# Second edge stage of a two-layer graph network on one core: the order of the matmuls in a group of edges, and the layout of the edge attributes

**Profile.** One profiled execution on the slowest core, in us unless ns is written; L12 is line 12 of the kernel. 1 busy time (PEld: TensorE's weight loads), 2 busy tenths in 40 slices (PEclk: granted clock), 3 DMA queues, 4 the chain that ended last, 5 costly groups with the idle time before them and its releaser, 6 DMA issues. The chain is left out here.

```text
span 4457.3 us, 78133 instructions
## 1 busy us (share of the span) xinstructions
PE 3423.4 (77%) x22728; PEld 2495.1 (56%) x22728; DVE 2256.9 (51%) x6165; ACT 1460.1 (33%) x4662; POOL 1828.4 (41%) x1962
## 2 busy tenths in 40 slices
PE   6577777776777688799777887877787877778679
PEld 4456666665666566688634444444444444446668
DVE  5454554545555477566534444444444444455732
ACT  5122222222222136233223333343333333323612
POOL 3555555555555421111244434444444444442134
PEclk9777788778787799899877778787877778778889
DMA  6322323232333356332322222222222222233611
GB/s 191 105 80 78 82 77 82 79 80 78 81 79 83 83 139 184 100 90 83 89 70 66 67 61 68 63 64 68 66 64 66 66 66 64 67 81 92 181 39 49
DMA packets 330288, 375.91 MB, mean 84 GB/s; under 512 B 179374, under 2 KB 236790, under 8 KB 329946
## 3 DMA queue, kind: packets, MB, share of 16 engines
q0 software_dynamic: 89712, 230.26, 18.7%
q1 hardware_dynamic: 238666, 140.84, 12.2%
q10 hardware_dynamic: 1696, 2.62, 0.2%
HBM read 310.75 MB, written 62.84 MB: 84 GB/s over the span
## 5 line engine op out<-in xcount | busy, mean ns | idle before, releaser
L1971 POOL DMA_INDIRECT e_rows<-tab,e_ix x804 | 762.0, 948 | 1029.7 <-ACT e_ix L2016 825.4
L581 POOL DMA_INDIRECT e_rows<-tab,e_ix x805 | 763.0, 948 | 686.4 <-ACT e_ix L689 458.9
L982 PE MATMUL e_pU<-e_ohp,e_rows 128*128 128x128 f32 x3340 | 574.0, 328 | 166.8 <-issue 158.8
L2221 PE MATMUL e_pU<-e_msg,e_oh 128*32 128x128 f32 (+1 forms) x6672 | 522.7, 334 | 222.6 <-issue 217.3
L982 PEld LDWEIGHTS e_pU<-e_ohp,e_rows 128*128 128x128 f32 x3340 | 527.3, 240 | 210.7 <-issue 205.4
L2151 DVE TENSOR_TENSOR e_msg<-e_pW,e_rows 128x256 f32<-128x256 f32 x417 | 176.6, 424 | 906.0 <-remote 614.0
L2221 PEld LDWEIGHTS e_pU<-e_msg,e_oh 128*32 128x32 f32 x6672 | 282.8, 119 | 442.9 <-issue 386.3
L2207 PE MATMUL e_pW<-e_w,e_hT 64*128 64x256 f32 x1668 | 386.3, 502 | 59.4 <-DVE e_msg L2153 26.7
L2153 DVE TENSOR_TENSOR e_msg<-e_pW,e_rows 128x384 f32<-128x384 f32 x834 | 422.2, 548 | 0.0
L695 ACT CAST e_ohT<-e_pT 64x640 bf16<-64x640 f32 x167 | 114.6, 686 | 936.8 <-remote 627.9
L2036 ACT COPY e_us<-e_pU 96x512 f32<-96x512 f32 x139 | 80.9, 582 | 747.7 <-PE e_pU L2221 401.1
(11 more groups left out here) (453 smaller groups left out, 5941.4 us busy)
## 6 DMA issues: line engine op xcount, KB each, us to landing
e_rows<-tab,e_ix POOLq DMA_INDIRECT x1609
xnT<-f_xnT SPq DMA_DIRECT2D x25, 250.0 KB, 3.1
e_xk<-xnT SPq DMA_DIRECT2D x25, 250.0 KB
xnT<-b_xT SPq DMA_DIRECT2D x25, 250.0 KB, 2.9
m_xnT<-xnT SPq DMA_DIRECT2D x25, 250.0 KB
xnT<-m_xT SPq DMA_DIRECT2D x25, 250.0 KB, 2.7
ffn_norm<-xnT SPq DMA_DIRECT2D x25, 250.0 KB
tab<-f_hrow SPq DMA_DIRECT2D x25, 227.5 KB
```

What stands on the lines that cost most here:

```text
L581: nc.gpsimd.indirect_dma_start(out=rows[:, s, j, :], out_offset=None, in_=env["tab0"], in_offset=bass.IndirectOffsetOnAxis(ap=at[:, j:j + ...
L982: nc.tensor.matmul(pU[:, s % 2, 2 * W * k:2 * W * (k + 1)], rows[:, s, j, 128 * k:128 * k + 128], ohp[:, s % 3, j, 2 * k:2 * k + 2, :], st ...
L1971: nc.gpsimd.indirect_dma_start(out=rows[:, r % PER, j, :], out_offset=None, in_=env["tab1"], in_offset=bass.IndirectOffsetOnAxis(ap=at[:, ...
L2221: last = nc.tensor.matmul(u8[:, 0:8:2, :] if c == 0 else u8[:, 1:2 + 2 * c:2 * c, :], oh[:, r % 2, ST * i + j, c, :], m[:, 0:4, :] if c == ...
```

**Timings so far.**

| what | before |
|---|---|
| median of three runs | 4465.97 us |
| profiled execution: its own time | 4459.36 us |
| profiled execution: span | 4457.3 us |
| mean granted TensorE clock | 0.816 |
| TensorE matmul busy | 3423.4 us (77%) |
| TensorE weight load busy | 2495.1 us (56%) |
| VectorE busy | 2256.9 us (51%) |
| GpSimd busy | 1828.4 us (41%) |
| ScalarE busy | 1460.1 us (33%) |
| first and last weight product of the second edge stage (L2207) | 2218.8 and 4070.2 us |

**Task.**

```python
h = silu(edge_scalars @ fc_w1 * (1.0 / sqrt(NES))) * SILU_NORM     # NES = 8 scalars, 64 hidden
w = h @ fc_w2 * (1.0 / sqrt(FCN))                                  # 256 weights for each edge
w_a, w_b, w_c, w_d = (w[:, :MUL], w[:, MUL:2 * MUL], w[:, 2 * MUL:3 * MUL], w[:, 3 * MUL:])
xg0, xg1 = y0[edge_src], y1[edge_src]                              # the gathered rows
ea0, ea1 = edge_attr[:, :1], edge_attr[:, 1:4]
mid0 = w_a * xg0 * ea0
mid1 = w_b * einsum('euc,ec->eu', xg1, ea1) * INV_SQRT3
mid2 = (w_c * xg0)[:, :, None] * ea1[:, None, :]
mid3 = (w_d * ea0)[:, :, None] * xg1
agg = segment_sum(concatenate([mid0, mid1, mid2, mid3]), edge_dst, num_segments=n)
```

**Patch.** The host lays `edge_attr_8` out as 139 blocks of 48 rows (six tiles by eight scalars) of 128 edges, and `edge_attr_4` as 139 blocks of 128 rows of 24 numbers. SyncE loads the 48 rows straight into `esT`, now five buffers deep; the transpose on TensorE, its copy on ScalarE, their semaphores and the tile `es` are gone. On TensorE a group now runs: the weight products of pairs 0, 2 and 1, both halves of the sums of the group before, the first product of the group after, then `flip` and the rest as before. VectorE takes the pairs in the same order 0, 2, 1. `squares` is divided into `kept` and `squares`, which are called one after the other. The rest is the same.

```diff
-        es = sb("es", [P, PER, T1, 8])
         ea = sb("ea", [P, PER, T1, 4])
-        esT = sb("esT", [8 * T1, 2, P])
+        esT = sb("esT", [8 * T1, PER, P])
...
                         if lo >= PER:
-                            sp.wait_ge(s_T, g - PER + 1)
+                            sp.wait_ge(s_F, g - PER + 1)
                             sp.wait_ge(s_oh, g - PER + 1)
-                        e8, e4 = (es_t, ea_t) if lo == GROUPS1 - 1 else (es_v[g], ea_v[g])
-                        sp.dma_start(es[:, s, :, :].rearrange("p (s j) f -> p s (j f)", j=ST), e8).then_inc(s_es[s], 16)
-                        sp.dma_start(ea[:, s, :, :].rearrange("p (s j) f -> p s (j f)", j=ST), e4).then_inc(s_es[s], 16)
+                        sp.dma_start(esT[:, s, :], a["edge_attr_8"][g]).then_inc(s_es[s], 16)
+                        sp.dma_start(ea[:, s, :, :].rearrange("p t f -> p (t f)"), a["edge_attr_4"][g])\
+                          .then_inc(s_es[s], 16)
...
-                    def attributes(g, s, lo):
-                        if lo >= 2:
-                            hold(act, s_F, g - 1)
-                        hold(act, s_T, g + 1)
-                        nc.scalar.copy(esT[:, s % 2, :], pT).then_inc(s_esT, 1)
...
-                        for i in range(PAIRS):
+                        for done, i in ((2, 0), (2, 2), (3, 1)):
                             if lo >= 1:
-                                bases.append(base_of(g - 1, i))
+                                bases.append(base_of(g - 1, len(bases)))
                             js = slice(2 * i, 2 * i + 2)
-                            v.wait_ge(s_W, g * PAIRS + i + 1)
+                            v.wait_ge(s_W, g * PAIRS + done)
...
-                    def front(g, s, lo, c):
-                        if lo >= 1:
-                            pe.wait_ge(s_h, g)
+                    def first(s, c):
                         hold(pe, s_es[s], (c + 1) * 32)
-                        nc.tensor.transpose(pT, es[:, s, :, :].rearrange("p j f -> p (j f)"), ident[:, :])\
-                          .then_inc(s_T, 1)
-
-                    def first(g, r):
-                        hold(pe, s_esT, g + 1)
                         for i in range(PAIRS):
-                            last = nc.tensor.matmul(pH[:, P * i:P * (i + 1)], w1[:, i, :], esT[:, r % 2, :],
+                            last = nc.tensor.matmul(pH[:, P * i:P * (i + 1)], w1[:, i, :], esT[:, s, :],
...
                         if i == 0:
                             pe.wait_ge(s_h, g + 1)
                             if lo >= 1:
-                                pe.wait_ge(s_msg, g * PAIRS)
+                                pe.wait_ge(s_msg, g * PAIRS - 1)
                         elif i == 1:
                             pe.wait_ge(s_oh, g + 1)
-                        else:
-                            pe.wait_ge(s_msg, g * PAIRS + 1)
+                            if lo >= 1:
+                                pe.wait_ge(s_msg, g * PAIRS)
...
-                        second(g, r, lo, 0)
+                        for i in (0, 2, 1):
+                            second(g, r, lo, i)
+                        if lo >= 1:
+                            for j in range(ST):
+                                sums(g - 1, r + 1, lo - 1, j)
                         if hi <= GROUPS1 - 2:
-                            front(g + 1, (q + 1) % PER, lo + 1, c + (1 if q == PER - 1 else 0))
-                        if lo >= 1:
-                            sums(g - 1, r + 1, lo - 1, 0)
-                        second(g, r, lo, 1)
-                        if lo >= 1:
-                            sums(g - 1, r + 1, lo - 1, 1)
-                        if hi <= GROUPS1 - 2:
-                            first(g + 1, r + 1)
-                        second(g, r, lo, 2)
+                            first((q + 1) % PER, c + (1 if q == PER - 1 else 0))
                         if lo >= 1:
                             flip(g - 1)
...
+def attributes_laid_out(rows, turned):
+
+    import numpy as np
+    groups = np.concatenate([rows[0:FULL1 * GE1].reshape(FULL1, SUB, P, ST, -1),
+                             rows[E - GE1:E].reshape(1, SUB, P, ST, -1)])
+    order = (0, 1, 3, 4, 2) if turned else (0, 2, 1, 3, 4)
+    return groups.transpose(order).reshape((GROUPS1, -1, P) if turned else (GROUPS1, P, -1))
```

More of the change, by code:

```diff
@@ L1927, in edges1 @@
         pH = pb("pH", [128, 512])
-        pT = pH[0:8 * T1, P * PAIRS:P * (PAIRS + 1)]
         pW, pU, pKV, pS = pb("pW", [P, 4, 512]), pb("pU", [128, 512]), pb("pKV", [128, 512]), pb("pS", [128, 512])
@@ L1937, in edges1 @@
         s_es = [sem(f"e1_es{i}") for i in range(PER)]
-        s_ix, s_T, s_esT, s_F, s_h, s_W, s_msg, s_eq, s_oh, s_acc, s_us, s_flip, s_add = (
-            sem("e1_" + n) for n in ("ix", "T", "esT", "F", "silu", "W", "msg", "equal", "oh", "acc", "copied", "flip",
+        s_ix, s_F, s_h, s_W, s_msg, s_eq, s_oh, s_acc, s_us, s_flip, s_add = (
+            sem("e1_" + n) for n in ("ix", "F", "silu", "W", "msg", "equal", "oh", "acc", "copied", "flip",
                                      "added"))
@@ L1944, in edges1 @@
         s_wf, s_dT, s_M, s_m1, s_G, s_wl = (sem("g1_" + n) for n in ("weights", "masked", "M", "m1", "G", "later"))
-        es_v, ea_v = (a[n][0:FULL1 * GE1].rearrange("(g s p j) f -> g p s (j f)", s=SUB, j=ST, p=P)
-                      for n in ("edge_attr_8", "edge_attr_4"))
-        es_t, ea_t = (a[n][E - GE1:E].rearrange("(s p j) f -> p s (j f)", j=ST, p=P) for n in ("edge_attr_8", "edge_attr_4"))
         def region(i):
@@ L2036, in copied, with kept @@
                         nc.scalar.copy(us[:, :], pU[0:QW, :]).then_inc(s_us, 1)
-                    def squares(c, n, lo):
+                    def kept(c, n, lo):
                         t, b = n // 2, n % 2
@@ L2044, in squares @@
                         act.wait_ge(s_cp, 4 * c + n + 1)
+                    def squares(n):
+                        t, b = n // 2, n % 2
                         for h in range(8):
@@ L2047, in squares @@
                             last = nc.scalar.activation(head, head, ACT.Square, accum_out=(ssk, ssv)[b][:, t, h:h + 1])
-                        last.then_inc(s_read, 1)
+                        return last
                     def root(c, t):
@@ L2065, in step @@
                             nc.scalar.activation(ta[0:1, 0:1], env["ones"][0:1, 0:1], ACT.Silu)
-                            attributes(0, 0, 0)
                             silu(0, 0, 0)
@@ L2069, in step @@
                             stage(g + 3, (q + 3) % PER, lo + 3)
-                        if hi <= GROUPS1 - 2:
-                            attributes(g + 1, r + 1, lo + 1)
                         if in_chunks(hi) and q >= 1:
-                            squares(c, q - 1, lo)
+                            kept(c, q - 1, lo)
+                            squares(q - 1).then_inc(s_read, 1)
                         if lo >= 1:
@@ L2282, in step @@
                                              skip_group_check=True)
-                            front(0, 0, 0, 0)
                             first(0, 0)
-                        second(g, r, lo, 0)
-                        if hi <= GROUPS1 - 2:
-                            front(g + 1, (q + 1) % PER, lo + 1, c + (1 if q == PER - 1 else 0))
-                        if lo >= 1:
-                            sums(g - 1, r + 1, lo - 1, 0)
-                        second(g, r, lo, 1)
-                        if lo >= 1:
-                            sums(g - 1, r + 1, lo - 1, 1)
-                        if hi <= GROUPS1 - 2:
-                            first(g + 1, r + 1)
-                        second(g, r, lo, 2)
+                        for i in (0, 2, 1):
[3 more added lines that the diff above has]
+                                sums(g - 1, r + 1, lo - 1, j)
+                        if hi <= GROUPS1 - 2:
+                            first((q + 1) % PER, c + (1 if q == PER - 1 else 0))
                         if lo >= 1:
@@ L2314, in edges1 @@
         window_loop(env, env["iotaW"][:, :], one_pass, s_gat,
-                    s_es + [s_ix, s_T, s_esT, s_F, s_h, s_W, s_msg, s_eq, s_oh, s_acc, s_us, s_flip, s_add,
+                    s_es + [s_ix, s_F, s_h, s_W, s_msg, s_eq, s_oh, s_acc, s_us, s_flip, s_add,
                             s_wk, s_xk, s_kv, s_read, s_ab, s_sd, s_ri, s_vs, s_gram, s_cp, s_wf, s_dT, s_M, s_m1, s_G, s_wl],
@@ L3030 @@
             continue
+        value = np.asarray(value)
+        if name in ("edge_attr_8", "edge_attr_4"):
+            value = attributes_laid_out(value, name == "edge_attr_8")
         value = np.ascontiguousarray(value)
```

**Forecast.** TensorE was taken to bound the second edge stage; 0.32, 0.12 and 0.4 us a group summed to 0.8 to 0.9, some 100 to 120 us, less a little for pair 1's product: 4365 us, between 4230 and 4475 us.

**Outcome.** About level: a run takes 0.39% more time than it did.

The kernel after the change takes 4483.42 us (median of 14 runs, 4474.16 to 4498.47), the kernel before, run beside it, 4468.05 us (median of 14 runs). The ratio is 1.0039, with a 95% interval from 1.0026 to 1.0053: slower by 0.4%, where 2.3% faster was forecast.

A forecast was written before the change was run, and what follows sets the result against it.

The forecast's parts named there:

- TensorE bounds the stage.: Second edge stage, 13.3 us a group: TensorE bounds it, though not by work alone, busy 315.88 of 400 us.
- 0.32 us a group from the transpose, 0.12 from the wait for messages.: TensorE, second edge stage: the transpose leaves it (0.32 us a group), as does its waiting for messages (0.12 us a group).
- A quarter of the 1.6 us of the crawl goes, 0.4 us.: TensorE's sums: of 1.6 us "issue" idleness a group, 0.4 us goes through ready weights and fewer, longer transfers beside gathers.
- the crawl would stay for the most part: TensorE's spaced-out matmuls in the sums: expected to stay mostly, since nothing in the rows ties them to the order.
- VectorE freed of the exchange: VectorE and TensorE: exchange over pair 2 goes, with part of VectorE's 207.2 us for weight products; messages leave the sums.
- The way to a slower kernel: Second edge stage: pair 1's product waits and silu is delayed; 0.4 us net a group gives 4520 us; slower, chance 0.12.
- the wait for the one-hot matrices: TensorE: pair 1's product waits for VectorE's additions and one-hot matrices in every group; part of the 0.4 us net.
- a later silu: ScalarE: the first product, now behind both halves of the sums, delays silu; part of the 0.4 us net a group.
- forecast 0.8 to 0.9 us: Sum of the gains a group on TensorE's path in the second edge stage, some 100 to 120 us over the stage.

**Why the prediction was wrong.**

**The main cause.** The second edge stage is paced by a loop that the change doesn't touch. In each group ScalarE copies the sums out, does the rest of its step (3.4 us), copies the next indices, GpSimd issues six gathers (0.95 + 7.21 us), and TensorE's sums end 2.0 us after the last of them, with or without the change: a period of 13.53 us before and 13.63 us after, and the 0.10 us over 139 groups are 14 of the 15.4 us that the kernel lost. When only the index copy was put directly behind the copy of the sums, the kernel after the change fell from 4483 to 4195 us (0.937 of the kernel before, which took 4480 us beside it), and the kernel before to 4202 us; when the gathers were left out from the sixth group on, the time was 3771 us. So what the change took off TensorE, ScalarE and the DMA queues was taken off engines that wait inside that loop. By what route the gathers hold up the end of the sums, with which they share no semaphore, stays open.

**"TensorE bounds the stage."** This is the step that failed: the prediction put the second edge stage on TensorE's path and added up what comes off TensorE. It was read from busy time, 316 of 400 us, and from "issue" idleness taken as TensorE's own. But TensorE was held up by something else: without gathers its idleness before the sums fell from 281.8 to 17.9 us. The question to ask was why GpSimd, at 42% busy, idles 825.4 us in front of its gathers for one small copy on ScalarE (839.6 us after the change). The row stands on the page of the kernel before, and the prediction says nothing of it:

```profile
L1971 POOL DMA_INDIRECT e_rows<-tab,e_ix x804 | 762.0, 948 | 1029.7 <-ACT e_ix L2016 825.4
```

**"0.32 us a group from the transpose, 0.12 from the wait for messages."** Right that both go, wrong that they lie on the path. With the new layout and no transpose, but the old order, the kernel took 4454.87 us beside 4479.72 us before, a ratio of 0.9943 (0.9923 to 0.9963): 0.2 us a group. That gain came mostly in ScalarE's part of the loop, whose stretch from the copy of the sums to the index copy fell from 3.36 to 3.20 us.

**"A quarter of the 1.6 us of the crawl goes, 0.4 us."** The crawl is the stretch in which TensorE passes its matmuls one by one with idle time between them, and a quarter was a guess. It did not go: "issue" idleness before the sums rose from 217.3 to 281.8 us over the stage. The statement beside it, that the crawl would stay for the most part, was right; its meaning was missed. If the sums can't end before the gathers do, taking work out of their way buys nothing.

**VectorE freed of the exchange.** This happened (782.7 to 189.7 us of waiting before the first message product of a pair, 2300 to 3900 us) and gave nothing: the same engine then waited 634.2 us before its additions, whose input comes from those same sums.

**The way to a slower kernel.** The prediction named the wait for the one-hot matrices and a later silu. The first grew, from 26.2 to 116.9 us of TensorE's idle time before the weight products, inside time that TensorE had to spare. The second is the one that counts, since silu stands between the copy of the sums and the index copy. But the reason given for it, that the first product is "now behind both halves of the sums", is a misreading of the change: it stood directly behind the second half before, too. Against the layout alone, the new order made that stretch 0.21 us longer (3.41 against 3.20) and the end of the sums 0.08 us later; 0.29 us over 139 groups is 40 us, and the kernel is slower by 1.0% than with the layout alone (1.0039 against 0.9943 of before), 43 us. The start of silu, taken from the copy of the sums and averaged over the five kinds of step, moved from 1.39 to 1.59 us. The cause of that isn't settled. In one kind of step silu came 0.30 us later (its table load 1.53 instead of 1.24 us after the copy), and the granted clock was at 1.2 GHz for 74% of the two microseconds ahead of the copy instead of 21%. In the kind with the largest delay, 0.40 us, it was the other way round: 25% instead of 84%.

**What the change is worth otherwise.** With the gathers left out from the sixth group on, the stage took 8.50 us a group in the kernel before and 8.19 us in the kernel after, one run each on two chips: an indication of 0.3 us, a third of the forecast 0.8 to 0.9 us.

**What to carry to other kernels.**

When an engine with a low busy share waits for one tiny instruction of another engine, in every step and for as long as it works, write down the loop that goes through both, with the distances between a few starts. They add up to the period in any case; look instead for one that varies from step to step and takes the period with it while the others stay, and test it by moving one instruction. Only what stands on that loop counts. An instruction that starts a long asynchronous job belongs at the earliest place in its engine's program, ahead of work that nobody outside waits for; here one moved call was worth 6%, and a new order of TensorE's program cost 1%. "Issue" idleness is no proof that an engine is short of time of its own.

**What the runs showed of the hardware.**

TensorE slows down while GpSimd's gathers are being issued. In the kernel after the change, some 50 matmul records follow the start of the first gather at full pace; where more are due, they then come one each 0.72 us, and ScalarE's copy of the sums starts 1.4 to 3.0 us after the end of the last gather. Leaving the gathers out ended this (281.8 to 17.9 us of idleness), a quarter of their bytes took off only a sixth (236.2 us), so it goes with the issuing or the number of rows, and little with the bytes. What it is in the chip was not shown: no run tells apart whether TensorE's data, its instructions or its signals to the others are held up. The Trainium skill, "SBUF — State Buffer", section "SBUF: two separate sides", says that a DMA can't be slowed by a compute operation, nor the other way round; the traces here show TensorE held up in the presence of gathers, by whatever route, so that sentence doesn't cover this case. The Trainium skill, "DMA: Bandwidth & Descriptors", section "SWDGE vs HWDGE vs iDMA", says that GpSimd writes the descriptors of such transfers itself, to rings in SBUF; the run with a quarter of the bytes and the same number of rows agrees with a cost by rows or descriptors but can't single it out, since the profile's packets also fell, from 48 to 32 a gather, and no run here shows the rings.

A matmul's record is no proof that it is done. In the kernel before, the records of the last weight products of a group end at 3011.16 us, and VectorE, which had ended its work before at 3010.05 us and in its program waits for nothing else there, starts at 3016.71 us, within 0.1 us of ScalarE's copy of the sums:

```profile
3010.57 0.59 PE L2207 MATMUL e_pW<-e_w,e_hT 64*128 64x256 f32 x3
...
3016.63 0.58 ACT L2036 COPY e_us<-e_pU 96x512 f32<-96x512 f32 x1 [7.05 <-remote]
3016.71 0.42 DVE L2151 TENSOR_TENSOR e_msg<-e_pW,e_rows 128x256 f32<-128x256 f32 x1 [6.65 <-remote]
```

The Trainium skill, "Perfetto Trace Analysis", section "Tensor Engine Instruction (MATMUL, LD_WEIGHTS)", says that the profiler gives the time at which a matmul begins to fetch its data, that its end is estimated, and that the semaphore follows later. The 5.5 us here agree in kind; so long a distance is not in it. Whether the work itself or only its semaphore was late isn't shown. Where the releaser reads "remote", the waiting engine's own start tells more of when it could go on than the record before it.
